# Feed-forward, attention and experts in one phase: q, k, v weights split in the feed-forward's last unit, first expert products between the last projections

### What does this kernel compute?

```python
# feed-forward, 16 blocks of 128
prob = jax.nn.softmax(xf @ Wr.T + br, axis=-1)
_, idx = jax.lax.top_k(prob, TOP_K)
h = jax.nn.gelu(einsum('nf,ibf->nib', xf, W1b)) * mask[:, :, None]
y = einsum('nib,fib->nf', h, W2b)
...
# attention: qkv = x @ w_qkv.T, q and k through ReLU, v extended by ones,
# vk = v^T k per head, out = vk q / (sum + 1e-15), then w_proj and b_proj
...
# experts: weights from sigmoid(logits / temperature), zone mask, top-2 fallback;
# (silu(x @ Wg) * (x @ Wu)) @ Wd per expert, summed with the weights
```

### What was edited?

The feed-forward becomes a part of the attention's phase: its five engine programs run first in the same block, on the same PSUM banks, and the barrier between them goes. Tensors of both stages share SBUF by explicit offsets. In the last unit, from the second batch on, ScalarE takes the high part and GpSimd the low part of one cut (128x512) of the q, k, v weights behind each block's hidden values; they overwrite the x of the batch just finished. TensorE turns the first x ahead of the last down product, VectorE takes its low part ahead of the last additions; batch 2 is normalized behind the last additions and batch 3 behind chunk 0. In the router, part 2 moves from behind chunk 14 into it, part 3 is halved, and its second half (part 4) moves behind the copy of v and the low part of the output. In the tail the first expert products move from ahead of an output's transposes to between them and its projection, four instead of three, and ScalarE copies the first of them out earlier.

```diff
 # feed-forward, gpsimd
+        def unit(u, first, last):
...
+                    nc.gpsimd.tensor_tensor(h_lo[:, f], h_f[:, f % 2], raw(h_hi[:, f]), ALU.subtract).then_inc(s_hlo, 1)
+                    if last and tt:
+                        pool.wait_ge(s_whi, F * (tt - 1) + f + 1)
+                        nc.gpsimd.tensor_tensor(wq_lo[tt - 1][:, f], w_qkv[:, f, bass.ts(tt - 1, DM)],
+                                                raw(wq_hi[tt - 1][:, f]), ALU.subtract).then_inc(s_wlo, 1)
...
 # feed-forward, scalar
+                    if last and tt:
+                        act.wait_ge(s_wq, 16)
+                        act.wait_ge(s_up, F * NB * u + F * tt)
+                        nc.scalar.activation(wq_hi[tt - 1][:, f], w_qkv[:, f, bass.ts(tt - 1, DM)],
+                                             ACT.Copy).then_inc(s_whi, 1)
...
 # feed-forward, tensor (ahead is turn_x(0))
+        for f in range(F):
+            if f == F - 1:
+                pe.wait_ge(s_hf, LAST_M - F + 1)
+                ahead()
+            down(LAST_M - F + f, f, NB - 1, UNITS - 1, False)
...
 # feed-forward, vector (ahead is low_x(0))
+        for f in range(F):
+            if f == F - 1:
+                ahead()
+            add_down(LAST_M - F + f, f, NB - 1, UNITS - 1)
+        for part in range(F):
+            finish(NB - 2, part)
+        return lambda: [finish(NB - 1, part) for part in range(F)]
...
 # attention, scalar
-            for i, (kt, w) in enumerate(W_CUTS):
-                if i == 2:
-                    cut_x(0)
-                nc.scalar.activation(wq_hi[:, kt, w], w_qkv[:, kt, w], ACT.Copy).then_inc(s_whi, 1)
+            ffn.scalar(act)
+            cut_x(0)
             for n in range(NCH):
                 chunk(n)
...
             x_high(0, 3)
+            take(0, 0, 0, s_e1, 0, 1)
+            take(0, 1, 0, s_e1, 0, 1)
             cut_out(TAIL + 3)
...
 # attention, tensor
+            ffn.tensor(pe, lambda: turn_x(0))
+            pe.wait_ge(f_end["s_hf"], f_end["hidden"])
             for n in range(NCH):
                 chunk(n)
...
             for c in range(CPB):
                 m = TAIL + c
-                if c < len(FIRST):
-                    up(0, *FIRST[c])
                 pe.wait_ge(s_olo, m + 1)
                 turn_out(m)
                 if c < CPB - 1:
                     attend(m + 1)
+                up(0, *FIRST[c])
                 pe.wait_ge(s_pa, m if c else m + 1)
                 project(m, (pv, pq)[c % 2])
...
 # attention, vector, in a chunk
+                if n == TOKENS_AT + 1:
+                    router(0, 2)
                 if n == TOKENS_AT + 2:
                     router(0, 3)
                 dve.wait_ge(s_v, n + 1)
...
                 if m >= 0:
                     low_out(m)
+                if n == TOKENS_AT + 2:
+                    router(0, 4)
...
-            for i, (kt, w) in enumerate(W_CUTS):
-                if i == 2:
-                    low_x(0)
-                dve.wait_ge(s_whi, i + 1)
-                tt_(wq_lo[:, kt, w], w_qkv[:, kt, w], raw(wq_hi[:, kt, w]), ALU.subtract).then_inc(s_wlo, 1)
+            finish_ffn = ffn.vector(dve, lambda: low_x(0))
             for n in range(NCH):
                 chunk(n)
+                if n == 0:
+                    finish_ffn()
...
-                ffn_phase(nc, t, ident, acc, gated=False, w_qkv=w_qkv)
-                attn_experts(nc, t, ident, acc, w_qkv)
+                ffn_attn_experts(nc, t, ident, acc, w_qkv)
```

More of the change, by code:

```diff
@@ L1498, in sb, with __init__, ffn_part, units @@
         return self.nc.alloc_sbuf_tensor_at(f"{self.tag}_{name}", shape, dt, offset=offset)
-def attn_experts(nc, t, ident, acc, w_qkv):
+class Part:
+    def __init__(self, sync, gpsimd, scalar, tensor, vector, **ends):
+        self.sync, self.gpsimd, self.scalar, self.tensor, self.vector = sync, gpsimd, scalar, tensor, vector
+        self.ends = ends
+def ffn_part(nc, t, ident, acc, k, pos, pu, pd, w_qkv, wq_hi, wq_lo, s_whi, s_wlo):
+    UNITS, NE, F = 4, 16, 4
+    LAST_M = F * NB * UNITS
+    m_ = Map(nc, "ffn", pos)
+    xc_hi, xc_lo = (m_.sb(n, [P, NB, KT, SEQ], F32R) for n in ("xc_hi", "xc_lo"))
+    dn_raw = m_.sb("dn_raw", [P, F, DM])
+    up_raw = m_.sb("up_raw", [P, F, KT, P])
+    up_hi, up_lo = (m_.sb(n, [P, F, KT, P], F32R) for n in ("up_hi", "up_lo"))
+    dn_hi, dn_lo = (m_.sb(n, [P, F, DM], F32R) for n in ("dn_hi", "dn_lo"))
+    h_hi, h_lo = (m_.sb(n, [P, F, SEQ], F32R) for n in ("h_hi", "h_lo"))
+    h_f = m_.sb("h_f", [P, 2, SEQ])
+    cmp1, cmp2 = (m_.sb(n, [P, CPB, NE, NE]) for n in ("cmp1", "cmp2"))
+    wts = m_.sb("wts", [P, NCH, NE])
+    rw_raw = m_.sb("rw_raw", [P, KT, NE])
+    rw = m_.sb("rw", [P, KT, 2 * NE], F32R)
+    rb = m_.sb("rb", [P, NE])
+    lower = m_.sb("lower", [P, NE, NE])
+    lg, pr, sel = (m_.sb(n, [P, CPB, NE]) for n in ("lg", "pr", "sel"))
+    sum1 = m_.sb("sum1", [P, CPB])
+    minus_half = m_.sb("minus_half", [P, CPB])
+    stats, mv, rstd = m_.sb("stats", [P, CPB, 6]), m_.sb("mv", [P, CPB, 2]), m_.sb("rstd", [P, CPB])
+    logT = dn_raw[0:2 * NE]
+    sem = lambda name: k.sem(f"ffn_{name}")
+    s_x = [sem(f"x_loaded{b}") for b in range(NB)]
+    s_x0 = [sem(f"x_chunk_loaded{c}") for c in range(CPB)]
+    s_small = sem("small_loaded")
+    s_lu, s_ld = sem("up_loaded"), sem("down_loaded")
+    s_mem = sem("constants_ready")
+    s_xT, s_xhi, s_xlo = sem("x_transposed"), sem("x_hi_ready"), sem("x_lo_ready")
+    s_rwhi, s_rwlo = sem("router_hi_ready"), sem("router_lo_ready")
+    s_lg, s_lgc = sem("logits_summed"), sem("logits_copied")
+    s_lgT, s_wts = sem("logits_turned"), sem("logits_on_tokens")
+    s_z, s_e = sem("router_to_act"), sem("router_from_act")
+    s_uhi, s_ulo = sem("up_hi_ready"), sem("up_lo_ready")
+    s_dhi, s_dlo = sem("down_hi_ready"), sem("down_lo_ready")
+    s_up = sem("hidden_summed")
+    s_hf = sem("hidden_ready")
+    s_hhi, s_hlo = sem("hidden_hi_ready"), sem("hidden_lo_ready")
+    s_dn, s_acc = sem("down_summed"), sem("down_added")
+    s_bn, s_mv, s_eps, s_rstd = (sem(n) for n in ("bn_stats_ready", "mv_ready", "eps_added", "rstd_ready"))
+    s_norm = sem("normalized")
+    s_wq = sem("qkv_weights_loaded")
+    c_dve = sem("dve_router_steps")
+    def units(eng, unit):
+        unit(0, True, False)
+        unit(1, False, False)
+        with eng.Fori(2, UNITS - 1) as u:
+            unit(u, False, False)
+        unit(UNITS - 1, False, True)
+    def sync(sp):
+        for c in range(CPB):
+            sp.dma_start(acc[:, c], t["x1"][c * P:(c + 1) * P, :]).then_inc(s_x0[c], 16)
+        sp.dma_start(rw_raw[:], t["f_router"]).then_inc(s_small, 16)
+        sp.dma_start(rb[:], t["f_rb"]).then_inc(s_small, 16)
+        def load_x(b):
+            sp.dma_start(acc[:, b * CPB:(b + 1) * CPB],
+                         t["x1"][b * SEQ:(b + 1) * SEQ, :].rearrange("(c p) d -> p c d", p=P)).then_inc(s_x[b], 16)
+        load_x(1)
+        load_x(2)
+        sp.dma_start(up_raw[:], t["f_up"][0, :, 0]).then_inc(s_lu, 16)
+        load_x(3)
+        sp.wait_ge(s_wts, 1)
+        sp.dma_start(dn_raw[:], t["f_dn"][0]).then_inc(s_ld, 16)
+        def unit(u):
+            sp.wait_ge(s_small, 32)
+            sp.wait_ge(s_ulo, F * u + F)
+            sp.dma_start(up_raw[:], t["f_up"][bass.ds(u + 1, 1), :, 0].rearrange(
+                "o p f k c -> (o p) f k c")).then_inc(s_lu, 16)
+            sp.wait_ge(s_small, 32)
+            sp.wait_ge(s_dlo, F * u + F)
+            sp.dma_start(dn_raw[:], t["f_dn"][bass.ds(u + 1, 1)].rearrange(
+                "o p f d -> (o p) f d")).then_inc(s_ld, 16)
+        sp.dma_start(w_qkv[:], t["qkv_w"]).then_inc(s_wq, 16)
+        unit(0)
+        with sp.Fori(1, UNITS - 1) as u:
+            unit(u)
+    def gpsimd(pool, ahead):
+        nc.gpsimd.memset(minus_half[:], -0.5).then_inc(s_mem, 1)
+        nc.gpsimd.memset(lower[:], 1.0).then_inc(s_mem, 1)
+        pool.wait_ge(s_mem, 2)
+        nc.gpsimd.affine_select(out=lower[:], in_=lower[:], compare_op=ALU.is_ge, fill=0.0, base=-1,
+                                pattern=[[1, NE], [-1, NE]], channel_multiplier=0).then_inc(s_mem, 1)
+        def unit(u, first, last):
+            for tt in range(NB):
+                for f in range(F):
+                    m = F * NB * u + F * tt + f
+                    pool.wait_ge(s_hhi, m + 1)
+                    nc.gpsimd.tensor_tensor(h_lo[:, f], h_f[:, f % 2], raw(h_hi[:, f]), ALU.subtract).then_inc(s_hlo, 1)
[3 more added lines that the diff above has]
+                                                raw(wq_hi[tt - 1][:, f]), ALU.subtract).then_inc(s_wlo, 1)
+                    if last and tt >= 2 and f == 1:
+                        deviations(tt - 1)
+        def deviations(n):
+            pool.wait_ge(s_mv, CPB * n)
+            inverse_deviations(nc, pool, mv[:], rstd[:], minus_half[:], s_eps, s_rstd, n)
+        units(pool, unit)
+        deviations(NB - 1)
+        ahead()
+        deviations(NB)
+    def scalar(act):
```

(225 more changed lines are left out.)

547 lines of the change are left out of this document (54 added, 493 removed).

### What did one profiled run look like?

The page is one execution under the profiler, slowest core; times in us unless marked ns, Lnnn a source line. Parts: engine busy times, 40 slices in busy tenths (PEclk is TensorE's granted clock), DMA queues, the critical chain, the costliest instruction groups (busy, mean ns, idle before and its releaser), DMA issues.

```text
span 2422.2 us, 30718 instructions
## 1 busy us (share of the span) xinstructions
PE 2297.6 (95%) x10684; PEld 1865.2 (77%) x10684; DVE 1587.8 (66%) x2366; ACT 848.9 (35%) x1368; POOL 719.0 (30%) x526
## 2 busy tenths in 40 slices
PE   8997999999978999997999799999999999999997
PEld 6786788888866888885887678777778778888885
DVE  5556677677756956666344666667667886666665
ACT  5444222222215322222232344323344444444441
POOL 0002333334421222221121343224323543333331
PEclk9998999999989999998999999999999999999999
DMA  5655222222214001001000121122101121111100
GB/s 200 219 152 156 62 70 69 69 69 69 70 49 174 18 18 35 1 1 40 1 1 1 46 86 53 53 105 79 53 27 53 53 87 52 52 52 52 52 35 35
DMA packets 91012, 155.37 MB, mean 64 GB/s; under 512 B 6288, under 2 KB 55440, under 8 KB 84256
## 3 DMA queue, kind: packets, MB, share of 16 engines
q1 hardware_dynamic: 90912, 154.07, 18.9%
HBM read 114.20 MB, written 39.85 MB: 64 GB/s over the span
## 4 chain that ended last, share of the span: by engine, by line
PE 45%; DVE 5%; issue 2%; ACT 1%; POOL 1%; POOLq 0%; DVEq 0%; ACTq 0%
PE attn_pvk L1482 4%; PE attn_pvk L1483 4%; PE attn_pvk L1484 4%; PE attn_pq L1482 2%; PE attn_pq L1483 2%; PE attn_pq L1484 2%; PE attn_pv L1482 2%; PE attn_po L1482 2%; PE attn_po L1483 2%; PE attn_po L1484 2%; PE attn_pv L1483 2%; PE attn_pv L1484 2%; PE attn_pv L86 1%; PE attn_pv L88 1%; PE attn_pv L87 1%
## 5 line engine op out<-in xcount | busy, mean ns | idle before, releaser
L2482 DVE TENSOR_TENSOR moe_a_lo<-moe_up_raw,moe_a_hi 128x512 fp32r<-128x512 f32 x192 | 183.4, 971 | 154.7 <-ACT moe_a_hi L1952 154.7
L1408 DVE SCALAR_TENSOR_TENSOR acc<-ffn_pd,ffn_wts,acc 128x512 f32<-128x512 f32 x256 | 177.9, 749 | 89.1 <-PE ffn_pd L88 88.7
L1834 POOL TENSOR_TENSOR moe_h_lo<-moe_c_t,moe_h_hi 128x512 fp32r<-128x512 f32 x96 | 128.7, 1341 | 353.1 <-ACT moe_h_hi L1952 353.1
L1482 PE MATMUL attn_pvk<-moe_b_hi,moe_a_hi 128*128 128x512 f32 x512 | 201.5, 394 | 13.5 <-ACT moe_c_last L2077 6.0
L1484 PE MATMUL attn_pvk<-moe_b_hi,moe_a_lo 128*128 128x512 f32 x512 | 200.7, 392 | 0.0
L1483 PE MATMUL attn_pvk<-moe_b_lo,moe_a_hi 128*128 128x512 f32 x512 | 200.3, 391 | 0.0
L1952 ACT ACTIVATE moe_c_t<-attn_pvk 128x512 f32<-128x512 f32 x192 | 113.4, 597 | 186.4 <-PE attn_pvk L1484 184.5
L1102 POOL TENSOR_TENSOR ffn_h_lo<-ffn_h_f,ffn_h_hi 128x512 fp32r<-128x512 f32 x64 | 89.9, 1404 | 279.6 <-ACT ffn_h_hi L1165 279.6
L2004 ACT ACTIVATE moe_c_t<-moe_c_t 128x512 f32<-128x512 f32 x96 | 60.4, 629 | 238.8 <-DVE moe_c_t L2554 238.8
L1952 ACT ACTIVATE moe_a_hi<-moe_up_raw 128x512 fp32r<-128x512 f32 x192 | 116.0, 624 | 56.5 <-POOL moe_up_raw L1804 56.5
L1482 PEld LDWEIGHTS attn_pvk<-moe_b_hi,moe_a_hi 128*128 128x128 f32 x512 | 96.7, 189 | 37.9 <-issue 11.1
(11 more groups left out here) (443 smaller groups left out, 6409.2 us busy)
## 6 DMA issues: line engine op xcount, KB each, us to landing
moe_up_raw<-in_e_up SPq DMA_DIRECT2D x28, 1024.0 KB, 5.8
moe_dn_raw<-in_e_dn SPq DMA_DIRECT2D x28, 512.0 KB, 3.6
xh<-in_out_hi SPq DMA_DIRECT2D x32, 256.0 KB, 2.6
zs<-in_out_z SPq DMA_DIRECT2D x32, 256.0 KB, 3.2
xl<-in_out_lo SPq DMA_DIRECT2D x32, 256.0 KB, 3.4
ssd_z_raw<-zs SPq DMA_DIRECT2D x16, 512.0 KB, 3.9
in_w_raw<-in_in_w SPq DMA_DIRECT2D x4, 1024.0 KB, 7.6
x<-xh SPq DMA_DIRECT2D x8, 512.0 KB, 4.2
```

The lines of the kernel that those rows point to most:

```text
L1408: stt(out=acc[:, ch], in0=pd[:, c], scalar=w, in1=acc[:, ch], op0=ALU.mult, op1=ALU.add).then_inc(s_acc, 1)
L1482: pe.matmul(out, lh, rh, start=first, stop=False, skip_group_check=True)
L1834: tt(h_lo[:, m, tok], src, raw(h_hi[:, m, tok]), ALU.subtract).then_inc(s_hlo, 1)
L2482: tt_(a_lo[q][:], src, raw(a_hi[q][:]), ALU.subtract).then_inc(s_alo, 1)
```

### How long did it take before?

| quantity | value |
|---|---|
| time, median of 3 | 2426.68 us |
| profiled execution | 2423.93 us, span 2422.2 us |
| TensorE busy | 2297.6 us (95%) |
| VectorE busy | 1587.8 us (66%) |
| ScalarE busy | 848.9 us (35%) |
| GpSimd busy | 719.0 us (30%) |
| granted TensorE clock, mean | 0.979 |
| TensorE busy and granted clock, 1040 to 1080 us | 40.00 of 40.00 us, 1.00 |
| TensorE busy and granted clock, 1100 to 1122 us | 7.00 of 22.00 us, 0.74 |
| TensorE busy and granted clock, 1122 to 1134 us | 11.97 of 12.00 us, 0.76 |
| TensorE busy and granted clock, 1350 to 1366 us | 10.19 of 16.00 us, 0.89 |
| TensorE busy and granted clock, 1382 to 1400 us | 14.50 of 18.00 us, 0.91 |

### Did it help?

Faster: a run takes 1.1% less time than it did.

The changed kernel takes 2400.43 us (median of 2398.9 to 2403.41 us), the kernel before 2426.68 us (2425.67 to 2428.04 us): 26.25 us less, ratio 0.9893 with a 95% interval of 0.9876 to 0.991. The profiled execution of the changed kernel took 2401.43 us.

What follows compares the result with a forecast made beforehand. The prediction took TensorE, busy for 95% of the span, to bound the kernel. About 19.5 us between feed-forward and attention plus about 8 us at the end of attention gave 2399 us, between 2391 and 2410 us.

Steps and rivals of the forecast that it cites:

- the seam: Between feed-forward and attention: removing TensorE's waits of 11.4 and 2.7 us, other waits and slow products gains about 19.5 us.
- the end of attention: Last chunks, router and output projections before the experts: shorter TensorE waits, with some clock regained, gain about 8 us.
- The weights' split in the feed-forward's last unit: Last feed-forward unit: GpSimd, a quarter busy, fits twelve subtractions of about 1.5 us; q, k, v weights ready for attention.
- The moved normalizations: First attention chunks: about 6.5 us per batch on VectorE cost nothing while TensorE has some 9 us of products per chunk.
- The router's move: End of attention: ranking a chunk earlier and last part behind the copy of v return about 3.4 of 4.2 us.
- The tail's reorder: Output projections and first expert slot: earlier copy and products between projections cut waits, less one division; about 4.6 us.
- a division of 1.7 us: At the output projections: one division left uncovered, the price of covering about 2 us of waits for o_lo.
- the early copy: First expert slot: copying the first expert product out earlier removes most of a 2.8 us TensorE wait.
- The waits between the projections: At the output projections: expert products placed there cover about 2 us of TensorE's waits for o_lo.
- The rival named in the forecast: Last unit and first chunks: GpSimd delays VectorE 18 us, normalizations hold v's copies 13 us; about 2432 us; slower: chance 0.02.

### Why was the prediction right, and where its sum was off?

The forecast was 2399 us, from 2391 to 2410 us; measured were 2400.43 us. Its sum was 27.5 us: 19.5 us at the seam and 8 us at the end of attention. By the traces, up to the end of the first expert slot, these measured 20.1 and 4.75 us, together 24.9 us. So the mechanism was right in the larger part, and that the time came within 1.5 us is partly luck: the end of attention gave 3.3 us less than forecast, and the medians lie 26.25 us apart, more than the traces account for. Part by part:

- **The seam between feed-forward and attention, forecast 19.5 us, measured 20.1 us.** This is the main cause. Before, TensorE stood 11.4 us until all engines had left the feed-forward's phase and 2.7 us for the first x, and ran its first attention products at 0.43 us instead of 0.23 us. Now the first query product starts right behind the last down product at full clock. What holds the gain is the order on VectorE: with all normalizations put back ahead of the transposes and the split of the first x, and everything else as changed (weights split early, no barrier), the kernel took 2419.74 us, TensorE stood 13.70 us again, and 18.15 of the 20.14 us were lost. The barrier's own cost was about 1.4 us: 1.5 us from the last normalization to the first transposes before, 0.1 us in that kernel. It had to go all the same, since it held the next stage until VectorE had finished all normalizations.
- **The weights' split in the feed-forward's last unit was counted as a condition, not as a gain.** That was right as far as tried. With the twelve cuts behind the last unit, and v's four of them behind GpSimd's part of a batch's normalization, the kernel took 2408.26 us; v's parts came 5.13 us late, and 2.3 us more went to half clock. Whether another order behind the unit would lose less was not tried. The two losses add up to more than the gain; late weights may cost nothing while the normalizations hold TensorE anyway, but no run has both.
- **The moved normalizations were let cost nothing.** They did: VectorE copied the first v at 1114.73 us, after 1.2 us of idle time, and the longest wait for any copy of v was 0.4 us.
- **The router's move, forecast 3.4 us, measured 4.2 us.** With it undone, the 4.2 us wait for the copy of v came back, the first slot ended 4.2 us later, and the kernel took 2404.25 us. That the two are one number is chance: the change takes 3.8 us off that wait and adds one of 0.8 us for the summed products of v and k, which VectorE now masks behind the router, and the remaining 1.3 us or so are clock, 0.57 behind the long wait and 1.00 in the changed kernel. The forecast had no clock at this place.
- **The tail's reorder, forecast about 4.6 us with the clock (8 us for the end of attention less 3.4 us for the router), measured 1.7 us.** This is the term that was mis-sized. It held that about 2 us of waits would be covered at the price of a division of 1.7 us, that an early copy of the first expert product would remove most of the first slot's wait of 2.8 us, and that the rest would come from the clock. The step that failed is the early copy. With the tail put back alone (2402.6 us) the first slot's two large waits are 2.9 and 3.9 us; in the changed kernel they are 3.1 and 4.4 us, 0.7 us more. TensorE did pass the place of the old wait without stopping, and then stood further on in the same slot, where it waits for ScalarE and VectorE to turn products into hidden values. The chain of the other engines sets the pace there, not TensorE's start. The clock gave nothing back either: twelve products ran at half clock behind the 4.4 us wait, about seven behind the 3.9 us wait. The waits between the projections did better than forecast, 5.3 us became 2.6 us, division included, which hid a part of the miss.

The kernel before had less of these two waits in the slot:

```profile
PE attn_pvk L1482 <- ACT moe_c_t L1952: 2.8, 1, 2.8
...
PE attn_po L1482 <- DVE moe_c_t L2554: 2.3, 1, 2.3
```

The clock takes a part in that slot. In the changed kernel, behind the 4.4 us wait, the stretches read (us, then PE busy with instructions, PEld, DVE, ACT and POOL left out of this view, PEclk, DMA share, GB/s):

```profile
1372.00:1376.40 4.40, 0.12 (x1) 0.79 0.23 93
1376.40:1381.50 5.10, 5.00 (x12) 0.51 0.00 0
1381.50:1386.00 4.50, 3.85 (x18) 1.00 0.00 0
```

Twelve products took 5.0 us at about half clock (1.2 GHz) where twelve at 0.23 us are 2.8 us, and they lie on the path, since the next hidden values need them. In the kernel before the low clock fell a little earlier, from 1389 to 1394 us (0.66), on products behind which TensorE waited for VectorE anyway. This may be why the router's and the tail's moves are worth 4.2 + 1.7 = 5.9 us one at a time but 4.75 us together: with either one put back, the slot keeps a wait of 4.4 or 3.9 us at this place, and only the kernel before has 2.3 us. The length of that wait alone does not settle it: in the kernel with the weight cuts behind the unit, whose tail and first slot are the changed kernel's, it was 2.8 us, about eight products behind it still took 0.43 us, and the slot ended only 0.6 us earlier after the first v (271.17 against 271.81 us). This was not tried by itself and stays open.

The rival named in the forecast, that GpSimd's subtractions hold up VectorE and the normalizations hold the copies of v, for 2432 us, did not happen (its own terms, 18 and 13 us less a gain of 27.5 us, give 2430 us): the last unit took as long as before, with TensorE busy 40.00 of 40.00 us from 1040 to 1080 us. The contention itself exists, and shows where four normalizations do meet four such subtractions, as in the kernel with the cuts behind the unit: 5.74 us. In the changed kernel the same four stand alone. Its timeline:

```profile
1111.62 1.92 DVE L1312 TENSOR_SCALAR acc<-acc,ffn_mv,ffn_rstd 128x512 f32<-128x512 f32 x4 [1.48 <-POOL ffn_rstd L962]
```

So the twelve cuts were cheap because of what they stood beside. The additions of the down products, read from PSUM, took 1.40 us a pair beside GpSimd's cuts (in the kernel with the cuts behind the unit) and 1.39 us without. The normalizations inside the last unit were held up, but no more than before: a pair took 1.97 us in either kernel (before, at 1093.09 us), beside GpSimd's subtraction for the hidden values (1.59 us in both), and the weight cut came only behind that. The changed kernel:

```profile
1094.39 1.97 DVE L1312 TENSOR_SCALAR acc<-acc,ffn_mv,ffn_rstd 128x512 f32<-128x512 f32 x2
1094.48 1.59 POOL L1096 TENSOR_TENSOR ffn_h_lo<-ffn_h_f,ffn_h_hi 128x512 fp32r<-128x512 f32 x1 [2.42 <-ACT ffn_h_hi L1149]
...
1096.03 1.45 POOL L1099 TENSOR_TENSOR attn_wq_lo<-w_qkv,attn_wq_hi 128x512 fp32r<-128x512 f32 x1
```

The Trainium skill says of this (page "SBUF — State Buffer", section "SBUF: two separate sides") that VectorE and GpSimd share a pair of ports as "an exclusive lock, not a bandwidth split", held for a whole instruction by whichever starts first, a GpSimd operation or a VectorE operation in a two-port mode or with two SBUF inputs (the latter only against a GpSimd operation that reads SBUF). The trace agrees: each of the four normalizations took about as long as one subtraction lasts (5.74 / 4 = 1.43 us against 5.48 / 4 = 1.37 us). They have one full-size SBUF input, so by this rule they would have run in a two-port mode, which no row here shows.

### What carries over to other kernels?

Where two stages meet, look at which work stands between the last product of one and the first of the next, and ask of each piece who needs it: here two batches of normalization were needed only several chunks later, and moving them, with the first x, out of that place was worth 18 us, where the barrier's own cost was about 1.4 us; but they could move only because the barrier went. Prepare the next stage's weights on engines that are a quarter busy, but not beside operations of VectorE that GpSimd holds up. Do not book a wait as gone because its product starts earlier: follow the chain of the other engines to the next place where TensorE needs them.

### What did the runs show of the hardware that was not expected?

Four VectorE normalizations (128x512, one full-size SBUF input) took 1.92 us alone and 5.74 us beside four GpSimd subtractions of 1.37 us each, three times as long, while GpSimd's own subtractions were hardly longer than the 1.28 us of the eight ahead of them. In the last unit two normalizations took 1.97 us beside one such subtraction of 1.59 us.

Behind a wait of 4.4 us in the first expert slot, and one of 5.1 us at the seam with the cuts behind the unit, TensorE's granted clock was 0.51 and 0.57, and twelve products took 2.2 and 2.3 us longer than at 0.23 us each. The length of the wait alone does not tell: in the changed kernel a wait of 3.1 us was followed by products at 1.00 (1369 to 1372 us), and in the kernel before one of 2.8 us by a clock of 0.66 (1389 to 1394 us).
